# Transposed scores straight after the scores, and one bias matmul a block

## The edit

In wide attention the transposed scores of half `t - 3` move to directly behind the scores of half `t`, ahead of K's projection and the transpose of the maxima. The order on the other engines and the ring of banks stay as they are. In sorted experts the four bias matmuls of 128 columns, each of which ended the sum of one 128-column part, become one of 512 columns over the whole bank, at the start of the sum; its moving operand repeats four bias columns 128 times each.

```diff
             for t in STEPS_OF:
                 if ok(t):
                     scores(t)
+                if ok(t - ST):
+                    scoresT(t - ST)
                 if ok(t + AHEAD):
                     project("k", t + AHEAD)
                 if t % 2 == 0 and ok(t - MAX_T):
                     turn_max((t - MAX_T) // 2)
-                if ok(t - ST):
-                    scoresT(t - ST)
                 if ok(t + AHEAD):
                     project("q", t + AHEAD)
...
                 wait(pe, act_done, i - 1)
+                pe.matmul(PS[i % 2][:].rearrange("p (c t) -> p c t", c=4), tab["b1T"][0:96, :],
+                          bias_rows[0:96, bass.ds(4 * expert[i], 4)].unsqueeze(2).to_broadcast([96, 4, 128]),
+                          start=True, stop=False, skip_group_check=True)
                 for c in range(4):
                     dst = PS[i % 2][:, 128 * c:128 * c + 128]
-                    for k, (a, x) in enumerate(((0, 0), (0, 1), (1, 0))):
-                        pe.matmul(dst, halves["up"][:, a, bass.ds(F * expert[i] + 128 * c, 128)], xT16[:, i % 3, x, :],
-                                  start=(k == 0), stop=False)
-                    last = pe.matmul(dst, tab["b1T"][0:96, :], bias_rows[0:96, bass.ds(4 * expert[i] + c, 1)].to_broadcast([96, 128]),
-                                     start=False, stop=True)
+                    for a, x in ((0, 0), (0, 1), (1, 0)):
+                        last = pe.matmul(dst, halves["up"][:, a, bass.ds(F * expert[i] + 128 * c, 128)], xT16[:, i % 3, x, :],
+                                         start=False, stop=(a == 1), skip_group_check=True)
                 last.then_inc(up_done, 1)
```

## The computation

```python
# layer 2, attention
q = (xn @ w_q).reshape(B, SQ, NUM_HEADS, DIM_HEAD)
kv = context @ w_kv
k, v = jnp.split(kv, 2, axis=-1)
scores = jnp.einsum('bqhd,bkhd->bhqk', q * SCALE, k)
attn = jax.nn.softmax(scores, axis=-1)
out = jnp.einsum('bhqk,bkhd->bqhd', attn, v).reshape(B, SQ, INNER)
out = out @ w_out + b_out
...
# layer 3, feed-forward
idx = jnp.argmax(logits, axis=-1)
for ei in range(e):
    h = jax.nn.gelu(xf @ W1[ei] + b1[ei], approximate=False)
    y = h @ W2[ei] + b2[ei]
    out = out + y * (gf * mask)[:, None]
```

## The kernel as it stood

| what | before |
|---|---|
| time, median of 3 | 1882.71 us (1881.04 to 1883.44) |
| profiled execution, its time | 1882.64 us |
| profiled execution, span of the trace | 1880.7 us |
| PE busy | 1508.9 us (80%) |
| DVE busy | 1216.7 us (65%) |
| ACT busy | 1166.5 us (62%) |
| POOL busy | 922.1 us (49%) |
| mean granted TensorE clock | 0.885 of full speed |
| chain that ended last | PE 7%, most of it in L1835, L1852 and L1837 |

### Profiler output for the unedited kernel

The page is one execution under the profiler, slowest core; times in us unless marked ns, Lnnn a source line. Parts: engine busy times, 40 slices in busy tenths (PEclk is TensorE's granted clock), DMA queues, the critical chain, the costliest instruction groups (busy, mean ns, idle before and its releaser), DMA issues. The chain is left out here.

```text
span 1880.7 us, 51323 instructions
## 1 busy us (share of the span) xinstructions
PE 1508.9 (80%) x17752; PEld 1015.1 (54%) x17783; DVE 1216.7 (65%) x2844; ACT 1166.5 (62%) x2291; POOL 922.1 (49%) x894
## 2 busy tenths in 40 slices
PE   3698996699985989659928999999955599954886
PEld 2365664344432666434416888888832366643664
DVE  4476774677774778566756777777645577857332
ACT  3266676455543999657756777777652499962342
POOL 3366776122223988613344444444421388964553
PEclk7799997799995999679959999999977599966999
DMA  5222210000003322010000000000001423231110
GB/s 169 79 65 56 67 47 1 6 1 0 0 7 94 95 81 73 2 45 0 0 5 2 3 3 3 3 3 3 3 6 49 138 81 89 64 91 31 41 51 16
DMA packets 73007, 73.95 MB, mean 39 GB/s; under 512 B 9984, under 2 KB 66278, under 8 KB 72560
## 3 DMA queue, kind: packets, MB, share of 16 engines
q1 hardware_dynamic: 69696, 65.06, 12.0%
q0 software_dynamic: 3120, 6.30, 1.2%
HBM read 40.79 MB, written 25.62 MB: 35 GB/s over the span
## 5 line engine op out<-in xcount | busy, mean ns | idle before, releaser
L1214 POOL TENSOR_TENSOR work<-work 128x512 f16<-128x512 f32 x384 | 435.1, 1159 | 152.9 <-ACT work L1052 138.2
L1126 DVE TENSOR_REDUCE work<-bank 128x4 f16<-128x512 f32 x384 | 257.9, 691 | 66.4 <-PE bank L971 64.1
L1051 ACT ACTIVATE work<-bank 128x512 f16<-128x512 f32 x384 | 243.6, 634 | 86.9 <-PE bank L983 80.3
L1052 ACT ACTIVATE work<-bank 128x512 f32<-128x512 f32 x384 | 244.8, 637 | 0.0
L786 POOL TENSOR_TENSOR work<-work 128x512 f16<-128x512 f32 x128 | 147.6, 1158 | 177.6 <-ACT work L653 176.5
L1601 POOL TENSOR_TENSOR work<-work 128x512 f16<-128x512 f32 x72 | 83.3, 1157 | 263.2 <-ACT work L1595 263.2
L1534 PE MATMUL bank<-xnT,stacks 128*128 (+1 forms) x744 | 202.6, 384 | 8.2 <-DVE work L1613 4.9
L971 PE MATMUL bank<-stacks 128*128 128x512 f16 x384 | 150.8, 395 | 31.0 <-DMA stacks<-in_k_rows 21.3
L1587 ACT ACTIVATE work<-bank 128x512 f32<-128x512 f32 x160 | 95.3, 597 | 109.3 <-PE bank L1534 109.0
L998 PE MATMUL bank<-stacks,work 128*128 128x9 f16 x1536 | 152.7, 168 | 8.3 <-POOL work L1214 6.4
L983 PE MATMUL bank<-work,stacks 128*128 128x128 f16 x1536 | 151.7, 222 | 0.5
(11 more groups left out here) (283 smaller groups left out, 3945.4 us busy)
## 6 DMA issues: line engine op xcount, KB each, us to landing
heads<-work SPq DMA_DIRECT2D x144, 128.0 KB, 2.4
stacks<-heads SPq DMA_DIRECT2D x192, 96.0 KB
work<-ctxT SPq DMA_DIRECT2D x24, 256.0 KB, 3.6
X<-in_x SPq DMA_DIRECT2D x4, 512.0 KB, 6.9
stacks<-in_ctx SPq DMA_DIRECT2D x4, 512.0 KB, 6.3
W_ffn<-in_F_up SPq DMA_DIRECT2D x1, 2048.0 KB, 7.5
W_ffn<-in_F_down SPq DMA_DIRECT2D x1, 2048.0 KB, 11.7
rows<-X SPq DMA_DIRECT2D x1, 2048.0 KB, 9.3
```

The lines of the kernel that those rows point to most:

```text
L1051: act.activation(Phi[:, quad, :], ps[:], ACT.Exp, scale=scale)
L1052: act.activation(P32[:, quad, :], ps[:], ACT.Exp, scale=scale).then_inc(s["exp_done"], 1)
L1126: dve.tensor_reduce(dst, PS[quad % 2][:].rearrange("p (h k) -> p h k", h=4), AX, ALU.max).then_inc(s["max_done"], 1)
L1214: pool.tensor_tensor(Plo[:, quad, :], P32[:, quad, :], Phi[:, quad, :], ALU.subtract).then_inc(s["plo_pool"], 1)
```

## Timing with the edit

New time over old: 1.0016, so close to no change.

| | before | after |
|---|---|---|
| time, median of 20 runs | 1882.26 us (1880.03 to 1884.30) | 1884.94 us (1883.61 to 1886.49) |
| ratio, 95% interval | 1 | 1.0016 (1.0009 to 1.0022) |
| span of the profiled execution | 1880.7 us | 1882.8 us |
| PE busy | 1508.9 us | 1485.3 us |
| ACT busy | 1166.5 us | 1162.1 us |

What follows compares the result with a forecast made beforehand. The prediction took TensorE as the limit in wide attention and as on the chain that ended last in sorted experts. It summed 1882.7 + 18 - 9 to about 1891 us, with a range from 1872 to 1902 us.

Steps and rivals of the forecast that it cites:

- The slowdown: Wide attention: a pair of steps (11.41 us) grows by about 0.6 us; some 30 pairs give 18 us more.
- the saving: Sorted experts: one bias pass over the same 512 columns instead of four matmuls saves 9 us over 32 blocks.
- TensorE's wait is for the exponentials: Wide attention: the next transposed scores need the last exponential, ending near 1187.7 instead of 1187.12, and wait until about 1187.75.
- Fewer changes of weight shape: Wide attention: two of four changes a step go, about 0.1 us each; alone about 12 us less over some 60 steps.
- The forecast's own price: Sorted experts: a bias matmul takes 0.13 us until the next product, 0.52 us a block; one pass about half.
- The sum, 1891 us: Whole kernel: 1882.7 us, plus 18 us in wide attention, minus 9 us in sorted experts.
- the chance of 0.63: Whole kernel: the chance given to slower, beside 0.24 for faster and 0.13 for within 0.2%.

## Looking back

### Why the prediction was wrong in its size

The measured outcome, 2.7 us slower, is the difference of two effects that almost cancel. The main cause of the slowdown is ScalarE's program order in wide attention, where the K store (its copy of the projected K out of PSUM) stands ahead of the exponentials: with TensorE's new order alone the kernel took 1899.4 us (17.1 us more), and with the same TensorE order but ScalarE's first exponentials put ahead of the K store it took 1867.7 us. Against it stands the cheaper bias in sorted experts: alone it took the kernel to 1868.8 us (13.5 us less). The slowdown was forecast well; the saving was put too low, at 9 us, and that is the step that failed.

- *Transposed scores first delay the K store by about 0.9 us, and with it ScalarE's whole queue by 0.6 us, so that the last exponential moves and TensorE waits in odd steps.* Right, mechanism and nearly the size. The K store came 0.88 us later, the exponentials ended 0.49 us later (5.81 instead of 5.32 us after the step's start), and a pair of steps (an even and an odd one) grew from 11.41 to 11.94 us where 0.6 us more was forecast. The forecast was 18 us, the trace shows 17.3 us in the stage.
- *TensorE's wait is for the exponentials.* Right for the wait that ends last, 0.43 us a pair ahead of the transposed scores, which start 0.05 us after the exponentials end. The forecast did not see the other one, 0.78 us ahead of the odd step's scores (0.17 us before), which need a bank that ScalarE's Q store and VectorE's low part behind it leave late. Both waits come from the same ScalarE queue, and the exponentials stand behind the Q store in it, so the sum held.
- *Fewer changes of weight shape save about 12 us if nothing else moves.* In the measured kernel the trace leaves 8.6 us for them (25.9 us more waiting, 17.3 us more time). With ScalarE's queue reordered as well, wide attention became 9.3 us shorter than before, though TensorE's weight loads waited about as long (24.9 us in all against 23.3 us), which leaves about 11 us. Both are remainders; no run took the changes of shape alone. A change from 64 rows to 128 stood at 0.11 us (1179.23 to 1179.34). The Trainium skill, "TensorEngine Tiling (Array Packing)", section Key Properties, says that changing the tiling mode drains TensorE; the trace agrees so far as it shows a gap there, of 0.11 us.
- *One bias pass instead of four saves 9 us, from 32 blocks.* This step failed: the saving was 13.5 us. The count was wrong, as there are 39 blocks (the turn of a block is issued 39 times, and the kernel's code has 32 + 7); and a block saved 0.35 us (1.64 to 1.29 us), not 0.26 us, the half of 0.52 us. The forecast's own price gives 8.3 us in 32 blocks, which it rounded up to 9, and 10.1 us in 39; the rest is the price. The one pass was priced well: it needs 0.23 us until the first product. The four were priced too low, from one gap of 0.13 us behind a bias matmul; the gap behind the fourth, ahead of the down product, was 0.23 us (1812.80 to 1813.03). And the forecast took the number of passes for the cost. With the four passes kept, and only the expert's register taken out of their addresses (so that the choice of the bias is left out), the kernel took 1863.4 us, 18.9 us less, and the up product of a block 1.13 us instead of 1.64 us. So the cost was the address computed for each bias matmul, and three of four of these went.
- *The sum, 1891 us.* The 18 us were 17.1 us and the 9 us were 13.5 us; with the sizes measured alone the sum is 3.6 us more than before, not 8 or 9 us. Because the sum was a small difference of larger terms, an error of 4.5 us in one of them made most of the forecast slowdown vanish, and the chance of 0.63 for slower by over 0.2% was too high.

### What to carry to other kernels

When a matmul is moved ahead of another on TensorE, write down for each consumer engine the order in which it takes the results: an engine that works in program order passes a delay of its first operation to all that follow, even to those whose inputs came earlier. Move the consumer's order with the producer's; here that turned 17.3 us lost in wide attention into 9.3 us gained there (the whole kernel took 14.6 us less than before, of which 3.1 us came with a higher granted clock in the next phase). Where matmuls take their addresses from a register, count the register operations in the queue, not only the passes or columns, and read the number of repetitions from a line's count before a price is multiplied by it.

### What the runs showed of the hardware that was not expected

A register operation in TensorE's queue is recorded with 46 ns, but leaving out four of them (12 to 8 a block) shortened the up product by 0.51 us, 0.13 us each, though the same 16 matmuls ran. Over the three kernels (12, 9 and 8 operations in 1.64, 1.29 and 1.13 us) the up product goes by their number, at about 0.14 us each. That the eight operations of the products cost as much as those of the bias is an estimate from these three times; no run took them out. And a change between weights of 96 and of 128 rows left no gap: with the fixed address a load of 96 rows began at 1802.16, took 0.10 us, and the next of 128 rows began at 1802.27, whereas a change from 64 to 128 rows in wide attention showed 0.11 us of idle time.
